# Batches of a transformer layer staggered: one batch's attention beside its neighbours' projections and feed-forward

## The edit

The three stages become one sequence of 256 blocks (batch, pair, group of four heads, half of the queries, key tile). Each block has four score products into two PSUM slots of two banks, two exponentials, and the value products of the block before. Beside block k of batch b run pieces of batch b+1's projections (AHEAD) and of batch b-1's feed-forward (BEHIND), which take turns in banks 6 and 7. Batch 0's projections (FIRST) come before all blocks, batch 3's feed-forward (FINAL) behind them. All loops are unrolled. The key product is merged into the query's (`bd = toqueries' * tokeys` per head, keys are `xd` itself), the value product into W_unify (`wvu`), so values are `xd` transposed. Row loads are issued for the next group once the scores of the group before are done.

```diff
-UNITS = GROUPS * KT * JH
-PROBS = 2 * JH
-SLOT = [u % 3 for u in range(UNITS - 4)] + [0, 1, 0, 2]
+BLOCKS = U * GROUPS * CHUNKS * KT
+RUN = KT
+PROBS = 6
+AHEAD = {
+    0: [("xs", 0), ("xn", 0)], 2: [("T", 0, 0)], 3: [("T", 0, 1), ("xs", 1)], 4: [("D", 0, 0)],
+    5: [("D", 0, 1), ("xn", 1)], 6: [("Q", 0, 0)], 7: [("Q", 0, 1)], 8: [("V", 0, 0), ("L", 0, 0)],
+    9: [("V", 0, 1), ("L", 0, 1)], 12: [("T", 1, 0)], 13: [("T", 1, 1)], 14: [("D", 1, 0)], 15: [("D", 1, 1)],
+    16: [("Q", 1, 0)], 17: [("Q", 1, 1)], 18: [("V", 1, 0), ("L", 1, 0)], 19: [("V", 1, 1), ("L", 1, 1)],
+    20: [("B0",)], 21: [("B1",)],
+}
+BEHIND = {
+    8: [("A", 0)], 9: [("A", 1)], 10: [("A", 2)], 11: [("A", 3)],
+    12: [("ys",)], 14: [("yr",)], 16: [("rs",)], 18: [("rf",)], 19: [("f", 0)], 21: [("f", 1)],
+    22: [("F", 0, 0)], 23: [("F", 1, 0)], 24: [("F", 0, 1)], 25: [("F", 1, 1)],
+    26: [("m0",)], 27: [("mx", 1)], 28: [("mx", 2)], 31: [("H", 0)], 32: [("H", 1)], 34: [("R",)],
+    37: [("C", 0)], 38: [("C", 1)],
+    40: [("M", 0), ("I", 0)], 41: [("M", 1), ("I", 1)], 42: [("M", 2), ("I", 2)], 43: [("M", 3), ("I", 3)],
...
+    50: [("O", 0)], 51: [("O", 1)], 52: [("O", 2)], 53: [("O", 3)], 54: [("O", 4), ("ts", 0)], 55: [("O", 5)],
+    56: [("O", 6), ("sc", 0)], 57: [("O", 7), ("sh", 0)], 58: [("ts", 1), ("vs", 0)], 59: [("sc", 1)],
+    60: [("sh", 1), ("vh", 0), ("ln", 0)], 61: [("vs", 1)], 63: [("vh", 1), ("ln", 1)],
+}
...
+            def scores(big):
+                n, g, c, kt = block_of(big)
+                if big % (2 * RUN) == 0:
+                    pe.wait_ge(rows_loaded[g], 16 * ((ROW_LOADS + 1) * n + ROW_LOADS))
...
+                for h in range(2):
+                    i = 2 * big + h
+                    if i >= 2:
+                        pe.wait_ge(exp_done, i - 1)
+                    for j in (2 * h, 2 * h + 1):
+                        ins = pe.matmul(bank(2 * (i % 2) + j % 2), krows[g][0:ROWS, j, kt * P:(kt + 1) * P],
+                                        qrows[g][0:ROWS, j, c * CHUNK:(c + 1) * CHUNK], start=True, stop=True)
+                    ins.then_inc(scores_done, 1)
...
+                for k in range(BLOCKS):
+                    big = BLOCKS * b + k
+                    scores(big)
+                    for kind, of, at in stage(b, k):
+                        piece(kind, of, at)
+                    if big:
+                        products(big - 1)
...
+                for k in range(BLOCKS):
+                    for h in range(2):
+                        exponential(2 * (BLOCKS * b + k) + h)
+                    for kind, of, at in stage(b, k):
+                        piece(kind, of, at)
```

More of the change, by code:

```diff
@@ L44, with stage, bank_uses, take @@
 LAST = DM + NP
+BLOCKS = U * GROUPS * CHUNKS * KT
+RUN = KT
+PROBS = 6
+AHEAD = {
[5 rows of a table added]
+}
+BEHIND = {
[11 rows of a table added]
+}
+FIRST = [
[4 rows of a table added]
+]
+FINAL = [
[7 rows of a table added]
+]
+def stage(b, k):
+    pieces = [(kind, b - 1, at) for kind, *at in BEHIND.get(k, ())] if b > 0 else []
+    if b < B - 1:
+        pieces += [(kind, b + 1, at) for kind, *at in AHEAD.get(k, ())]
+    return pieces
+FILLS = ("T", "D", "Q", "V", "B1", "A", "F", "H", "R", "C", "M", "I", "O")
+def bank_uses():
+    uses, filled = {}, [0] * 8
+    def take(pieces, banks, n):
+        for kind, b, at in pieces:
+            if kind in FILLS:
+                k = banks[n % len(banks)]
+                uses[(kind, b, *at)] = (k, filled[k])
+                filled[k] += 1
+                n += 1
+        return n
+    take([(kind, 0, at) for kind, *at in FIRST], range(8), 0)
+    before = list(filled)
+    n = 0
+    for b in range(B):
+        for k in range(BLOCKS):
+            n = take(stage(b, k), (6, 7), n)
+    take([(kind, B - 1, at) for kind, *at in FINAL], (6, 7, 0, 1, 2, 3, 4, 5), 0)
+    return uses, before
+USES, FILLED_FIRST = bank_uses()
 def pair_rows(pp):
     return 2 * DM if pp < PP - 1 else LAST
+def block_of(big):
+    n, r = divmod(big, GROUPS * CHUNKS * KT)
+    g, r = divmod(r, CHUNKS * KT)
+    c, kt = divmod(r, KT)
+    return n, g, c, kt
 def build(nc, x, W_down, tokeys, toqueries, tovalues, W_unify, b_unify, mix_kernel, W1, b1, W2, b2,
@@ L119, in build, with over @@
         shift_v = sb("shift_v", [P, TILES])
[L122 to L126, removed]
+        qrows = [sb(f"qrows{g}", [P, JH, T], BF16) for g in range(GROUPS)]
+        krows = [sb(f"krows{g}", [P, JH, T], BF16) for g in range(GROUPS)]
+        vst = [sb(f"vst{g}", [P, KT, JH, 2 * S]) for g in range(GROUPS)]
+        probs = sb("probs", [P, PROBS, 2 * CHUNK])
+        turned = sb("turned", [P, 2, CHUNK])
+        joined = sb("joined", [P, CHUNKS, CHUNK])
+        rec = sb("rec", [P, CHUNK // 32])
+        def over(tile, at, shape, dt=F32):
             n = 1
@@ L155, in build @@
[L155 to L164, removed]
@@ new lines, in build @@
+        xfT = sb("xfT", [P, U, T + 2])
+        shared = sb("shared", [P, 8 * T])
+        xm = over(shared, 0, [P, U, T])
+        hid = over(shared, 2 * T, [P, T])
+        hm = over(shared, 3 * T, [P, PP, T])
+        xn = over(shared, 0, [P, CT, E])
+        xnT = over(shared, T, [P, U, CHUNK])
+        rest = over(shared, 2 * T, [P, 2, CHUNK])
+        xdT = over(shared, 3 * T, [P, 2, U, CHUNK])
+        parts_b = over(shared, 5 * T, [P, 2 * PARTS, U, CHUNK], BF16)
+        wide = probs.rearrange("p k t -> p (k t)")
@@ L183, in build @@
+        parts_a = over(wide, 0, [P, 2 * PARTS, U, CHUNK], BF16)
+        tokn = over(wide, 3 * T, [P, 3 * U, P // S, S])
+        wu = over(wide, 3 * T + 3 * U * P, [P, U, E])
+        tok = over(wide, 3 * T + 3 * U * P + U * E, [P, 3, U, S])
+        zeros = over(wide, 4 * T + U * E + T // 2, [P, B * H * PARTS * T // P], BF16)
+        filled = [sem(f"filled{k}") for k in range(8)]
+        emptied = [sem(f"emptied{k}") for k in range(8)]
         consts = sem("consts")
@@ L284, in _, with nmax, shiftp, shiftr @@
+        def nmax(b):
+            return free_unit(b)[:, 0:JH * TILES]
+        def shiftp(b):
+            return free_unit(b)[:, 2 * P:2 * P + PARTS * P // 2].bitcast(BF16).rearrange("p (r t) -> p r t", r=PARTS)
+        def shiftr(b):
+            return free_unit(b)[:, 4 * P:5 * P]
         @block.sync
         def _(sp):
[L287 to L290, removed]
@@ L292, in _ @@
+            load_x(0)
+            load_x(1)
+            for c in range(CHUNKS):
+                store_parts(0, c)
+            for g in range(GROUPS):
+                load_rows(0, g)
             sp.dma_start(shift_d.rearrange("n g j r t -> (n g j r t)").rearrange("(p f) -> p f", p=P),
                          zeros[:, :]).then_inc(shift_zeroed, 16)
[L296 to L303, removed]
@@ new lines, in _ @@
+            later_weights()
+            sp.wait_ge(shift_zeroed, 16)
+            safe_or(sp, 0, lambda: row_maxima(0))
+            load_x(3)
+            for b in range(B):
+                if b >= 2:
+                    store_out(b - 2, 1)
+                if b < B - 1:
+                    store_parts(b + 1, 0)
+                load_rows(U * b + 1, 0)
+                if b < B - 1:
+                    store_parts(b + 1, 1)
+                load_rows(U * b + 1, 1)
+                if b < B - 1:
+                    load_rows(U * b + 2, 0)
+                    safe_or(sp, b + 1, lambda: row_maxima(b + 1))
+                    shift_load(sp, U * b + 2, 0, rows_loaded[0])
+                if b >= 1:
+                    store_out(b - 1, 0)
+                if b < B - 1:
+                    load_rows(U * b + 2, 1)
+                    shift_load(sp, U * b + 2, 1, rows_loaded[1])
@@ L439, in _, with second_part @@
-            for g in range(GROUPS):
-                values(0, g, True)
-            with pool.Fori(1, NPAIR) as n:
-                for g in range(GROUPS):
-                    values(n, g, False)
-            pool.wait_ge(pv_done, GROUPS * KT * NPAIR)
-            const(pool.memset(xfT[:, :, 0:1], 0.0))
-            const(pool.memset(xfT[:, :, T + 1:T + 2], 0.0))
-            const(pool.memset(hid[DM:DM + 1, :], 1.0))
-            every = slice(0, TILES)
+            def second_part(b, c, k):
+                r = 2 * U * (CHUNKS * b + c) + k
+                w, u = 1 - k // U, k % U
+                pool.wait_ge(rest_ready, r + 1)
+                if k == 0:
+                    wait_parts_free(pool, b, c)
+                pool.tensor_copy(parts_of(b, c)[:, w * PARTS + 1, u, :], rest[:, k % 2, :]).then_inc(m_ready, 1)
@@ new lines, in values @@
+            def values(ng):
+                n, g = divmod(ng, GROUPS)
+                b, u = divmod(n, U)
+                for c in range(CHUNKS):
+                    wait_emptied(pool, "V", b, c, u)
+                if ng < GROUPS:
+                    pool.wait_ge(ones_ready, 2 * GROUPS)
+                else:
+                    pool.wait_ge(pv_done, 2 * RUN * (ng - 1))
```

(199 more changed lines are left out.)

1343 lines of the change are left out of this document (550 added, 793 removed), and 13 rows, old and new, of tables (BEHIND, FINAL, FIRST).

## The program it belongs to

```python
x = L0_attn_x                                                  # (4, 1024, 256)
# attention
xd = (x @ W_down).reshape(b, t, h, s)                          # of layernorm(x)
keys = jnp.einsum('bthk,hik->bthi', xd, tokeys) * scale
queries = jnp.einsum('bthk,hik->bthi', xd, toqueries) * scale
values = jnp.einsum('bthk,hik->bthi', xd, tovalues)
dot = jnp.einsum('bqhs,bkhs->bhqk', queries, keys)
attn = jax.nn.softmax(dot, axis=-1)
out = jnp.einsum('bhqk,bkhs->bqhs', attn, values).reshape(b, t, e)
return out @ W_unify + b_unify
# feed-forward
x_mixed = _mix(x, mix_kernel)                                  # three neighbouring tokens
h = jnp.einsum('bsd,pdm->bspm', x_mixed, W1) + b1
stacked_paths = jnp.einsum('bspm,pmd->bspd', h, W2) + b2
scores = jnp.tanh(x_mixed @ Wo1 + bo1) @ Wo2 + bo2
idx = jnp.argmax(scores, axis=-1)
weights = jax.nn.one_hot(idx, P, dtype=stacked_paths.dtype)
collapsed = jnp.einsum('bspd,bsp->bsd', stacked_paths, weights)
return _layernorm(x + collapsed, gamma, beta)
# the layer
x = x + _layernorm(_L0_attn_ref(_layernorm(x, axis=-1), ...), axis=-1)
x = x + _layernorm(_L0_ffn_ref(_layernorm(x, axis=-1), ...), axis=-1)
```

## Baseline

| | before |
|---|---|
| time, median of three runs (lowest to highest) | 928.18 us (927.51 to 928.55) |
| the profiled execution's own time | 929.04 us |
| its span in the profile | 927.3 us |
| TensorE (PE) busy | 823.6 us, 89% |
| ScalarE (ACT) busy | 626.5 us, 68% |
| VectorE (DVE) busy | 339.3 us, 37% |
| mean granted clock of TensorE | 0.961 |

### Its profile

One profiled execution on the slowest core, in us unless ns is written; L12 is line 12 of the kernel. 1 busy time (PEld: TensorE's weight loads), 2 busy tenths in 40 slices (PEclk: granted clock), 3 DMA queues, 4 the chain that ended last, 5 costly groups with the idle time before them and its releaser, 6 DMA issues.

```text
span 927.3 us, 12710 instructions
## 1 busy us (share of the span) xinstructions
PE 823.6 (89%) x4254; PEld 306.1 (33%) x4254; DVE 339.3 (37%) x829; ACT 626.5 (68%) x751; POOL 101.3 (11%) x120
## 2 busy tenths in 40 slices
PE   4866979999999999999999999999469999989880
PEld 2433522222222222222222222223325665537260
DVE  7956930111011011101110110112573879785854
ACT  2442559999999999999999999996244335171311
POOL 5322210000000000000000000000110113121213
PEclk9988989999999999999999999999779999999995
DMA  4699440553255135415532551300000001000011
GB/s 149 179 181 194 136 137 11 60 70 45 26 69 69 25 44 69 56 26 56 69 43 26 69 69 26 43 0 1 0 0 1 1 1 38 9 23 23 0 46 46
DMA packets 43895, 49.52 MB, mean 53 GB/s; under 512 B 9317, under 2 KB 31278, under 8 KB 43862
## 3 DMA queue, kind: packets, MB, share of 16 engines
q1 hardware_dynamic: 37218, 46.89, 29.5%
q10 hardware_dynamic: 6644, 2.23, 1.2%
HBM read 31.93 MB, written 17.17 MB: 53 GB/s over the span
## 4 chain that ended last, share of the span: by engine, by line
PE 72%; DVE 13%; issue 6%; ACT 2%; SPq 2%; DMA 2%; POOL 2%; POOLq 0%; DVEq 0%; ACTq 0%
PE psum L1221 27%; PE psum L1206 27%; PE psum L1331 5%; PE psum L1306 4%; PE psum L1259 2%; DMA qk_parts<-comb 2%; PE psum L1280 2%; DVE region L949 2%; PE psum L1132 1%; ACT region L576 1%; SPq L301 1%; PE psum L1144 1%; POOL ln_v_rstd L394 1%; DVE region L1009 1%; DVE shift_v L1020 1%
## 5 line engine op out<-in xcount | busy, mean ns | idle before, releaser
L576 ACT ACTIVATE region<-psum 128x1024 f32<-128x1024 f32 x512 | 483.6, 1029 | 31.9 <-PE psum L1206 31.9
L1206 PE MATMUL psum<-region 99*128 99x512 bf16 x1024 | 269.3, 385 | 7.9 <-ACT region L576 5.5
L1221 PE MATMUL psum<-region 128*32 128x512 f32 x2048 | 272.8, 605 | 0.1
L863 DVE STREAM_TRANSPOSE region<-psum 128x512 f32<-128x512 f32 x32 | 23.0, 717 | 463.2 <-PE psum L1221 463.1
L1206 PEld LDWEIGHTS psum<-region 99*128 99x128 bf16 x1024 | 79.0, 98 | 285.4 <-ACT region L576 216.0
L1306 PE MATMUL psum<-region,w 128*128 128x512 f32 (+1 forms) x160 | 80.3, 626 | 9.7 <-DVE vall L978 9.4
L1221 PEld LDWEIGHTS psum<-region 128*32 128x32 f32 x2048 | 40.4, 108 | 109.8 <-issue 108.3
L1331 PE MATMUL psum<-w,vall 128*128 128x256 f32 (+1 forms) x320 | 71.8, 382 | 0.0
L1331 PEld LDWEIGHTS psum<-w,vall 128*128 128x128 f32 (+1 forms) x320 | 59.9, 190 | 11.3 <-issue 3.3
L646 ACT CAST region<-psum 128x512 bf16<-128x512 f32 (+1 forms) x40 | 23.0, 585 | 59.4 <-PE psum L1319 53.7
L437 POOL COPY region<-vall 128x512 f32 (+1 forms) x16 | 9.8, 617 | 445.4 <-PE psum L1221 445.4
(11 more groups left out here) (128 smaller groups left out, 606.6 us busy)
## 6 DMA issues: line engine op xcount, KB each, us to landing
region<-qk_parts SPq DMA_DIRECT2D x192, 128.0 KB
qk_parts<-comb SPq DMA_DIRECT2D x48, 256.0 KB, 3.0
xall<-in_L_attn_x SPq DMA_DIRECT2D x8, 512.0 KB, 3.4
out<-region SPq DMA_DIRECT2D x8, 512.0 KB, 2.9
w<-in_L_ffn_W ACTq DMA_DIRECT2D x2, 288.0 KB
w<-in_L_ffn_W ACTq DMA_DIRECT2D x1, 512.0 KB
shift_parts<-zeros SPq DMA_DIRECT2D x1, 384.0 KB, 2.3
region<-shift_parts SPq DMA_DIRECT2D x14, 24.0 KB
```

The source lines that it names most:

```text
L576: act.activation(probs[:, s % PROBS, :], bank(2 * SLOT[s], 2), ACT.Exp, scale=SCALE).then_inc(exp_done, 1)
L863: dve.transpose(den[:, c * CHUNK:(c + 1) * CHUNK], bank(6 + c)).then_inc(acc_read, 1)
L1206: ins = pe.matmul(bank(2 * SLOT[s] + c), krows[g][0:ROWS, j, kt * P:(kt + 1) * P], qrows[g][0:ROWS, j, c * CHUNK:(c + 1) * CHUNK], start=T ...
L1221: ins = pe.matmul(bank(6 + c)[j * 32:(j + 1) * 32, :], vst[g][:, kt, j, :], probs[:, (m * JH + j) % PROBS, c * CHUNK:(c + 1) * CHUNK], sta ...
```

## On the chip

Change in run time: +6.4%.

| | before | after |
|---|---|---|
| time, median | 928.37 us (927.51 to 928.86) | 988.28 us (983.73 to 989.91) |
| span of the profiled execution | 927.3 us | 982.0 us |
| TensorE busy | 823.6 us | 822.2 us |
| ScalarE busy | 626.5 us | 614.4 us |

The ratio is 1.0639, interval 1.0601 to 1.0677: slower by 6.4%. TensorE's busy time has hardly changed, and the span has grown by 55 us. The profiled execution of the changed kernel is the fastest of its four (983.73 us); where a span or a window of it is compared, that execution is meant.

A forecast was written before the change was run, and what follows sets the result against it. The prediction took TensorE to bound the kernel: 735 us for the middle, less 30 of slack, plus 10 for queues, 715; with 65 at the head and about 100 at the tail, 880 us, range 850 to 910.

The forecast's parts named there:

- TensorE decides, 507 us of attention plus 228 us of pieces: Middle: TensorE bounds it; 256 blocks at 1.98 us, 507 us, plus three projections (54) and three feed-forwards (174), 735 us.
- TensorE has some slack, 30 us: Attention: TensorE could absorb 0.2 us in each of some 150 blocks holding its pieces, taking 30 us off the middle.
- The in-order queues cost 10 us: Middle: in-order queues of small pieces give 10 us back after the slack, making 715 us.
- The strongest way to the other side: Attention: two score slots and pieces between products starve ScalarE, then TensorE; 0.3 us in 256 blocks, 985 us; slower, 0.06.
- Its milder time, 945 us: Attention: the same starvation by two slots and pieces, if only blocks with pieces pay; the kernel takes 945 us.
- Head 65 us, tail 100 us: Ends: first batch's projections, stores and row loads alone, 65 us; last batch's feed-forward as a serial chain, about 100.
- Its four terms (49, 23, 18 and 15): Tail: first unify product to first inner product 49 us, masks and inner products 23, outer 18, norms and store 15.
- less in front: Tail: a reduction, given no size of its own, that brought the last batch's feed-forward to about 100 us.

## Afterwards

### Why the prediction was wrong

**The outcome and its main cause.** The kernel became slower by 60 us (928.4 to 988.3), where 880 us were predicted. The change moves work beside the attention, and the attention had no room: TensorE set its pace. With every exponential of the kernel before cut to half of its columns (484 us of ScalarE's work became 279), that kernel still took 926.9 us, and two blocks of its attention 3.93 us as before. So three batches' projections and feed-forwards cost their whole TensorE time in the new place: a block with an inner product takes 4.20 us, one with an outer product 4.13, one without pieces 1.97 where nothing else disturbs it. Beside the 15 us that the merged weights save, only TensorE's idle time could be won, 104 us of 927, of which 98 lay outside the attention. The change turned it into 160 us: 62 before the first exponential, 43 in the attention, 55 after it.

**What lay on the losing side**, as far as runs show it:
- Two score slots instead of three. In the kernel before, with one and the same order of products, two slots took 956.1 us and three 921.8: 34 us. In the changed kernel only blocks without a large piece feel it, since elsewhere TensorE is late anyway. Halving the exponentials there brought 39 blocks from 2.25 to 1.97 us, 11 us in all. The changed kernel with three slots was not run.
- ScalarE's in-order queue. Halving the exponentials gave back 29 us of the middle in all, and 13 of them in nine blocks of each later batch, where ScalarE also has norms, copies and mixing to do. A norm that waits for VectorE is another matter: it holds the exponentials behind it, TensorE idles some 4 us, and halving them took only 0.1 us off that block. Moving one such norm two blocks later took about 12 us out of three batches. The Trainium skill, PSUM — Partial Sum Buffer, "Engine vs sequencer instructions", says that ScalarE's queue is strictly first in, first out; this trace agrees, with 4.04 us of TensorE's time behind a 2.65 us wait.
- The head of the lone batch. Its rows go through DRAM with no other batch beside them: TensorE waits 22.85 us for them, and the first exponential another 13, because its buffer lies over zeros whose store is issued behind 24 row loads. With that store issued earlier, the first exponential starts at 74.0 us in place of 87.1.

**"TensorE decides, 507 us of attention plus 228 us of pieces": right.** Without slack and waits this made 735 us for the middle. It took 776; with every exponential of the changed kernel halved 746, in which TensorE is busy for 721. The outer products' part was tested: with one fifth of their matmuls and every hand-over kept, 24 blocks fell from 4.13 to 2.40 us, 41.5 us in all, and the span by 41.1.

**"TensorE has some slack, 30 us": false, and this is the step that failed first.** It was read from the stretch of 130 to 160 us of the kernel before: 31 operations of ScalarE in 30 us at a granted clock of 0.92, as many as at full clock. One count in thirty is 3%, too coarse, and 0.92 was the mean of two levels of the clock. Windows of that stretch (columns as in the windows of the result; the clock is the third number from the end):

```profile
130.00:132.00 2.00, 2.00 (x6) 0.52 (x4) 0.00 (x0) 2.00 (x4) 0.00 (x0) 0.50 0.84 279
132.00:134.00 2.00, 2.00 (x6) 0.51 (x4) 0.00 (x0) 2.00 (x4) 0.00 (x0) 0.50 1.03 343
...
136.00:140.00 4.00, 4.00 (x29) 0.97 (x30) 0.00 (x0) 3.29 (x4) 0.00 (x0) 1.00 0.02 4
```

At 0.50 TensorE had only score products to do, since the first value product starts at 134.19 us; from 136 us the clock stood at 1.00. A block with its value products at a lower clock, on which the slack was to show, hardly occurs in this stretch. The blocks of 1.97 us with half the exponentials show the floor directly. The Trainium skill, Perfetto Trace Analysis, "Optimization Strategy", says that interleaving may help regimes whose most-contended engine differs. Here it was TensorE in the attention (502 of 508 us) and the most loaded but for waits in the feed-forward too (232 of 290), so interleaving could only fill waits.

**"The in-order queues cost 10 us": too small.** The middle took 41 us more than its 735. Of these 29 went with the halved exponentials, and 12 with the norm that was moved. The strongest way to the other side was named with its mechanism (two slots, pieces between scores and products) and a time of 985 us at worst, but with a chance of 0.06. That this time lies close to the measured 988 is luck: 0.3 us in each of 256 blocks was supposed, 77 us, where the blocks that fell from 2.25 to 1.97 us make 11, and the head and the tail, 41 us longer than forecast, filled the difference. Its milder time, 945 us, does not follow from its own terms: no slack and 0.3 us in 150 blocks give 955.

**Head 65 us, tail 100 us: 87 and 119.** The head was short by 22 us, of which the zeros' store is 13; the other 9 were not tested. The tail was short by 19. Its four terms (49, 23, 18 and 15) add up to 105, and 5 were taken off for "less in front", which no run shows: from its first unify product (868.5) to its first inner product (917.3) it took 49 us, as the kernel before. Masks with inner products took 25 instead of 23, outer products 17.5, and the norms with the store 22 instead of 15. The rest lies ahead of the first unify product, 6 us, which the sum had left out. The granted clock was 0.78 in this stretch, against 0.91 in the feed-forward before. Its first unify products took 8.83 us at 0.81, where they took 7.14 at 1.00 in the kernel before; TensorE had idled 4.56 us ahead of them, and 0.89 in the kernel before.

Summed: 30 us of slack that was not there, 31 of waits and stalls above the 10 allowed, 22 at the head and 19 at the tail are 102 us, the distance from 880 to the span of 982. The 31 are what is left of the middle when the other terms are taken off; the tests above account for them.

### To carry to other kernels

Before two stages are put side by side, add up the busiest engine over both: what can be won is its idle time, not the length of the stages. Whether an engine is full in a stage is tested, not read: halve the work of the other engine there and see whether the time moves. And count what each batch that is left alone at the ends will wait for, and which buffers the pieces take from the main loop; here three slots of PSUM became two, which costs 34 us when done to the kernel before alone.

### What the runs showed of the hardware

- A wait in the middle of a group of matmuls is counted as busy. With two score slots in place of three and the same order of products the kernel before was 34 us slower, its scores read as 290.8 us busy instead of 267.7, and only 11.9 us of idle time stood ahead of them instead of 2.3. One score product reads as 0.39 us while four take 0.97, so the records overlap and hide a short gap. The Trainium skill, Trainium Kernel Development and Optimization, "Performance Expectations", says that matmul busy time is a bad metric for the distance to roofline, because matmuls are pipelined; these rows agree that it says little.
- It also recommends the busy share of weight loads (beside the share of peak FLOPs). Here that is 23% in the attention before (118 of 508 us), where TensorE was full. The test with halved exponentials told what neither busy share did.
- The order of products did not change the rate within the attention: three pairs of score products, value products, one pair, value products (the kernel before) took 3.93 us for two blocks, and two pairs before each group of value products 1.97 us a block. The 0.7% that the second order gained over the kernel before lie mainly where one pair (batch, eight heads) gives way to the next.
- The store of 384 KB of zeros took 17.4 us to land, issued behind 24 row loads and with the DMA engines at a share of 1.06. Issued ahead of them it landed in 2.3 us.
